# Weights in 512-column blocks, one folded layer norm, and attention in halves of the array, in an eight-core attention and mixture-of-experts kernel

### What does this kernel compute?

```python
x = x + attention(_layernorm(x), ctx)          # _layernorm and _ln: (x - mean) / sqrt(var + 1e-5)
x = x + moe(_layernorm(x))
def attention(h, cond):
    ln_out = _ln(h, ln_w, ln_b)                # a second norm right behind the first
    q  = _ln(_fp8_linear(ln_out, wq,  wq_scale,  q_in_scale), ...)    # clip(x / in_scale), round to bf16, then fp8
    k  = _ln(_fp8_linear(ln_out, wk,  wk_scale,  k_in_scale), ...)
    v  =     _fp8_linear(ln_out, wv,  wv_scale,  v_in_scale)
    core = _gqa(q, k, v)                       # softmax(q k / sqrt(128)) v, per sequence of 64 tokens
    qx = _ln(_fp8_linear(ln_out, wqx, wqx_scale, qx_in_scale), ...)
    kx, vx = split(cond @ w_kv_x.T);  kx = _ln(kx, ...)
    cat = concatenate([core, _gqa(qx, kx, vx)])
    return (_div_clamp_fp8(cat, proj_smooth) @ wproj.T) * (proj_in_scale * proj_w_scale)
```

### What was edited?

The weights of the attention are stored on the host in blocks of 512 columns with the rows of a partition side by side, loaded in twelve (and four) transfers, each with its own semaphore. The peaks of the four input scales, before a reduction over 0.5 MB of rows sent to all partitions, are made from `vec` by a transpose and a small matmul. The two layer norms become one with a changed gain and epsilon. Scores are written for each half of the output partitions, values for each half of the contracted rows, each half into its own bank. The values' second bank is now T_BANK[1], which the transposes of Q and of the probabilities use too. `VALUE_BANKS` names the two; V_BANK and S_BANK change places.

```diff
-ATTN_COLS = 6144
-QKV_AT = {TQ: 0, TK: 2048, TV: 3072, TX: 4096}
+def attn_block(j, blk):
+    return 4 * j + blk if j < 2 else 8 + 2 * (j - 2) + (blk - 1)
...
-        w_attn = sb("w_attn", [P, KC, ATTN_COLS], F16)
-        w_kv = sb("w_kv", [P, KC, 2048])
+        w_attn = sb("w_attn", [P, 12, KC, BLK], F16)
+        w_kv = sb("w_kv", [P, 2, 2, KC, BLK])
...
-        pT = sb("pT", [P, 4, 2, P])
+        pT = sb("pT", [P, 4, P])
...
-        P_BANK, T_BANK, S_BANK, V_BANK, H_BANK, Y_BANK = (0, 1), (2, 3), 4, 5, 6, 7
+        P_BANK, T_BANK, V_BANK, S_BANK, H_BANK, Y_BANK = (0, 1), (2, 3), 4, 5, 6, 7
...
-        def values_bank(t, half):
-            return bank[Y_BANK if half and t < 2 else V_BANK]
+        VALUE_BANKS = (T_BANK[1], V_BANK)
+        def value_head(lc):
+            return banks[:, T_BANK[1]:V_BANK + 1, 64 * lc:64 * lc + 64]
...
-            sp.dma_start(scale_rows[:, :, :], in_rows.rearrange("p (a n) -> p a n", a=4)).then_inc(s_rows, 16)
...
-            def load_attn(j, ty, src, c0, n):
-                at = QKV_AT[ty] + c0
-                pool.dma_start(w_attn[:, :, at:at + n], src[:, c0:c0 + n].rearrange("(c p) n -> p c n", p=P))\
-                    .then_inc(s_attn[j], 16)
+            def load_attn(j, blk):
+                i = attn_block(j, blk)
+                pool.dma_start(w_attn[:, i, :, :], w_blocks[i, :, :].rearrange("p (c n) -> p c n", c=KC)).then_inc(s_attn[i], 16)
...
-            load_attn(0, TK, wkT, 0, 512)
-            load_attn(0, TQ, wqT, 0, 1024)
+            load_attn(0, 0)
+            load_attn(0, 1)
...
-            load_attn(0, TV, wvT, 0, 512)
...
                 if (t, j) == (-1, 0):
                     made(pool.memset(eps_head[:, :, :], P * EPS))
+                    load_attn(0, 2)
+                    load_attn(0, 3)
                 if (t, j) == (-1, 1):
-                    load_self(1)
+                    for blk in range(4):
+                        load_attn(1, blk)
...
                 if has(t + 1) and j == 0:
-                    pool.wait_ge(ln1_step, by(6, t + 1, 2))
+                    pool.wait_ge(ln1_step, by(3, t + 1, 2))
                     pool.sem_inc(apart, 1)
-                    power(ln1_pow, ln_r[:, :], ln_mv[:, 1:2], 4, t + 1, 0)
-                if has(t + 1) and j == 1:
-                    pool.wait_ge(ln1_step, by(6, t + 1, 5))
-                    pool.sem_inc(apart, 1)
-                    power(ln1_pow, ln_r[:, :], ln_mv[:, 1:2], 4, t + 1, 2)
+                    power(ln1_pow, ln_r[:, :], ln_mv[:, 1:2], 2, t + 1, 0, 1.0 + EPS, EPS * EPS)
...
                     for i in range(4):
                         lc = 4 * half + i
-                        last = act.activation(cat[:, lc, :], values_bank(t, half)[:, i * P:i * P + P], ACT.Copy,
+                        last = act.activation(cat[:, lc, :].rearrange("p (b s) -> p b s", b=2), value_head(lc), ACT.Copy,
...
-                    act.activation(pT[0:64, :, 0, :], tb[0:64], ACT.Copy)
-                    act.activation(pT[64:128, :, 1, :], tb[64:128], ACT.Copy).then_inc(pT_ready, 1)
+                    act.activation(pT[:, :, :].rearrange("p g n -> p (g n)"), bank[T_BANK[1]][:, :], ACT.Copy).then_inc(pT_ready, 1)
...
             def peaks():
-                dve.wait_ge(s_rows, 16)
-                dve.tensor_reduce(in_peak[:, :], scale_rows[:, :, :], AX.X, ALU.max, apply_absolute_value=True).then_inc(tab_step, 1)
+                dve.wait_ge(s_vec, 16)
+                dve.tensor_reduce(in_abs[:, :], in_scales, AX.X, ALU.max, apply_absolute_value=True).then_inc(in_abs_ready, 1)
...
+                dve.wait_ge(abs_turned, 1)
+                dve.tensor_reduce(peak_row[:, :], bank[S_BANK][0:4, 0:P], AX.X, ALU.max).then_inc(tab_step, 1)
+                dve.wait_ge(tab_step, 2)
+                dve.tensor_copy(peak_rows[:, :], peak_row[:, :].broadcast_to([4, P])).then_inc(tab_step, 1)
...
-                    dve.tensor_scalar(yln[:, :], xin[:, :], ln_mv[:, 0:1], ln_r[:, :], ALU.subtract, ALU.mult).then_inc(ln1_step, 1)
-                    dve.tensor_scalar(zln[:, :], yln[:, :], ln_mv[:, 0:1], ln_r[:, :], ALU.subtract, ALU.mult).then_inc(ln1_step, 1)
-                    dve.bn_stats(ln_stat[:, :], yln[:, :]).then_inc(ln1_step, 1)
-                    dve.bn_aggr(ln_mv[:, :], ln_stat[:, :]).then_inc(ln1_step, 1)
+                    dve.tensor_scalar(zln[:, :], xin[:, :], ln_mv[:, 0:1], ln_r[:, :], ALU.subtract, ALU.mult).then_inc(ln1_step, 1)
...
                     elif blk == 1:
-                        pe.wait_ge(pT_ready, by(4, t3, j3 + 1))
+                        pe.wait_ge(cat_scaled, by(8, t3, 2 * j3 + 2))
...
-                        elif t == 0:
-                            pe.wait_ge(s_attn[j], 48)
...
+                        i = attn_block(j, blk)
+                        if t == 0:
+                            pe.wait_ge(s_attn[i], 16)
...
-                def values(half):
...
-                    for i in range(2):
-                        g = 2 * half + i
-                        last = nc.tensor.matmul(values_bank(t, half)[:, 256 * i:256 * i + 256], vals[:, j2, g * P:g * P + P],
-                                                pT[:, g, :, :].rearrange("p b (h s) -> p h b s", h=2),
-                                                start=True, stop=True)
+                def values():
...
+                    for g in range(4):
+                        for s in range(2):
+                            rows = slice(64 * s, 64 * s + 64)
+                            last = nc.tensor.matmul(bank[VALUE_BANKS[s]][:, P * g:P * g + P], vals[rows, j2, g * P:g * P + P],
+                                                    pT[rows, g, :], start=True, stop=True)
                     last.then_inc(pv_done, 1)
...
                     for g in range(4):
                         for bt in range(2):
-                            last = nc.tensor.matmul(bank[S_BANK][:, P * g + 64 * bt:P * g + 64 * bt + 64],
-                                                    qkT[:, 4 + 2 * g + bt, :],
-                                                    qkT[:, g, 64 * bt:64 * bt + 64], start=True, stop=True)
+                            for h in range(2):
+                                last = nc.tensor.matmul(bank[S_BANK][64 * h:64 * h + 64, P * g + 64 * bt:P * g + 64 * bt + 64],
+                                                        qkT[:, 4 + 2 * g + bt, 64 * h:64 * h + 64],
+                                                        qkT[:, g, 64 * bt:64 * bt + 64], start=True, stop=True)
                     last.then_inc(scores_done, 1)
...
```

More of the change, by code:

```diff
@@ L107, in bass_xattn_moe @@
         out_scale = sb("out_scale", [P, 1])
-        scale_rows = sb("scale_rows", [P, 4, H])
+        in_abs = sb("in_abs", [P, 4])
+        peak_row = sb("peak_row", [4, 1])
+        peak_rows = sb("peak_rows", [4, P])
         in_peak = sb("in_peak", [P, 4])
@@ L180, in bass_xattn_moe @@
         yout = sb("yout", [P, H])
-        bank = [es.enter_context(nc.psum_tensor(f"bank{i}", [P, 512], F32)) for i in range(8)]
-        P_BANK, T_BANK, S_BANK, V_BANK, H_BANK, Y_BANK = (0, 1), (2, 3), 4, 5, 6, 7
+        banks = es.enter_context(nc.psum_tensor("bank", [P, 8, 512], F32))
+        bank = [banks[:, i, :] for i in range(8)]
+        P_BANK, T_BANK, V_BANK, S_BANK, H_BANK, Y_BANK = (0, 1), (2, 3), 4, 5, 6, 7
         s_vec, s_wd, s_wg = sem("vec_in"), sem("wdown_in"), sem("wgate_in")
-        s_attn = [sem(f"wattn_in{j}") for j in range(4)]
-        s_wkv = [sem(f"wkv_in{j}") for j in range(2)]
+        s_attn = [sem(f"wattn_in{i}") for i in range(12)]
+        s_wkv = [sem(f"wkv_in{i}") for i in range(4)]
         s_wp = [sem(f"wproj_in{j}") for j in range(4)]
         s_up = sem("wup_in")
-        s_rows = sem("scale_rows_in")
+        in_abs_ready, abs_turned, peak_spread = sem("in_abs_ready"), sem("abs_turned"), sem("peak_spread")
         const_step = sem("const_step")
@@ L304, in _ @@
             sp.dma_start(xin[:, :], x[0:P, :]).then_inc(x_in, 16)
-            sp.dma_start(scale_rows[:, :, :], in_rows.rearrange("p (a n) -> p a n", a=4)).then_inc(s_rows, 16)
             sp.dma_start(vec[:, :], vecs).then_inc(s_vec, 16)
             def load_kv(h):
-                for c0 in (512 * h, 1024 + 512 * h):
-                    sp.dma_start(w_kv[:, :, c0:c0 + BLK], wkvT[:, c0:c0 + BLK].rearrange("(c p) n -> p c n", p=P))\
-                      .then_inc(s_wkv[h], 16)
+                for v in range(2):
+                    sp.dma_start(w_kv[:, h, v, :, :], kv_blocks[2 * h + v, :, :].rearrange("p (c n) -> p c n", c=KC))\
+                      .then_inc(s_wkv[2 * h + v], 16)
             sp.dma_start(cin[:, :], cond[0:P, :]).then_inc(c_in, 16)
@@ L343, in _ @@
             next_input(0)
-            sp.wait_ge(s_attn[0], 48)
-            sp.wait_ge(s_attn[1], 48)
+            sp.wait_ge(s_attn[3], 16)
             load_kv(0)
+            sp.wait_ge(s_attn[7], 16)
             load_kv(1)
@@ L415, in setup_later @@
```

(100 more changed lines are left out.)

56 lines of the change are left out of this document (20 added, 36 removed).

### What did one profiled run look like?

How to read it: one execution, slowest core, us unless ns; L and a number is a source line. 1 busy time by engine, 2 the same in 40 slices (tenths; PEclk the granted TensorE clock), 3 DMA queues, 4 the chain that set the end, 5 groups by cost and what they waited for, 6 DMA issues and landing times.

```text
span 310.9 us, 5546 instructions; the slowest of 8 cores (307.0 to 310.9 us)
## 1 busy us (share of the span) xinstructions
PE 262.2 (84%) x1684; PEld 202.2 (65%) x1684; DVE 231.3 (74%) x747; ACT 180.5 (58%) x422; POOL 167.8 (54%) x340
## 2 busy tenths in 40 slices
PE   0036678888868988899999999989999999999996
PEld 0012436556555765678878785868687868988995
DVE  5774857997987979999576989997566776766341
ACT  1102657947949775685756858595556776631310
POOL 5504999675836748491928446736527290323031
DMA  7999999995000030000000001000000000000000
GB/s 120 97 174 147 326 301 285 196 106 70 0 0 2 2 96 2 0 1 2 1 2 0 19 1 34 2 1 4 0 2 0 17 15 4 4 0 0 2 19 17
DMA packets 12797, 16.11 MB, mean 52 GB/s; under 512 B 1056, under 2 KB 9984, under 8 KB 12768
## 3 DMA queue, kind: packets, MB, share of 16 engines
q0 software_dynamic: 6336, 5.24, 14.2%
q1 hardware_dynamic: 6432, 10.51, 11.5%
HBM read 20.12 MB, written 0.52 MB: 66 GB/s over the span
## 4 chain that ended last, share of the span: by engine, by line
PE 37%; POOL 18%; DVE 14%; ACT 12%; issue 12%; DMA 5%; POOLq 0%; ACTq 0%; DVEq 0%
PE bank L1247 11%; PE bank L1332 6%; PE bank L1259 5%; DMA w_attn<-in_wvT 5%; POOL rstd L498 4%; PE bank L1206 4%; PE bank L1198 3%; DVE stats L821 3%; PE bank L1220 3%; ACT qkT L560 3%; ACT raw L568 3%; ACT raw L696 3%; POOL rstd L497 3%; POOL raw L504 2%; ACT cat L598 2%
## 5 line engine op out<-in xcount | busy, mean ns | idle before, releaser
L1206 PE MATMUL bank<-w_attn,xp 128*128 128x512 f16 x192 | 51.8, 397 | 14.6 <-DMA w_attn<-in_wvT 9.3
L462 POOL TENSOR_TENSOR act_ff<-gu,combs 128x256 f32<-128x256 f32 x28 | 20.9, 745 | 68.8 <-DVE gu L864 57.2
L1247 PE MATMUL bank<-xnT,w_up 128*128 128x128 f32 x448 | 54.2, 275 | 0.0
L1247 PEld LDWEIGHTS bank<-xnT,w_up 128*128 128x128 f32 x448 | 53.2, 192 | 0.8
L821 DVE BATCH_NORM_STATS2 stats<-raw 128x6 f32<-128x128 f32 x192 | 41.1, 278 | 9.4 <-ACT raw L568 9.4
L598 ACT ACTIVATE cat<-bank,inv_smooth 128x128 bf16<-128x128 f32 x128 | 36.3, 367 | 7.2 <-PE bank L1220 7.2
L568 ACT ACTIVATE raw<-bank 128x512 f32<-128x512 f32 x48 | 29.5, 616 | 18.7 <-PE bank L1206 12.3
L1206 PEld LDWEIGHTS bank<-w_attn,xp 128*128 128x128 f16 x192 | 18.4, 103 | 32.5 <-issue 16.5
L560 ACT ACTIVATE qkT<-bank,vec,ln_scale 128x512 f32<-128x512 f32 x48 | 38.5, 806 | 0.1
L1165 PEld LDWEIGHTS bank<-ident,raw 128*128 128x128 f32 x192 | 23.1, 141 | 20.7 <-DVE raw L831 7.7
L1332 PE MATMUL bank<-qkT 128*128 128x64 f32 x256 | 31.3, 275 | 4.8 <-ACT qkT L560 4.8
(11 more groups left out here) (132 smaller groups left out, 457.9 us busy)
## 6 DMA issues: line engine op xcount, KB each, us to landing
w_kv<-in_wkvT SPq DMA_DIRECT2D x4, 512.0 KB, 9.0
w_proj<-in_wprojT POOLq DMA_DIRECT2D x4, 512.0 KB, 18.8
w_up<-in_w1T SPq DMA_DIRECT2D x1, 1760.0 KB, 16.5
w_up<-in_w3T SPq DMA_DIRECT2D x1, 1760.0 KB, 21.1
w_down<-in_w SPq DMA_DIRECT2D x1, 1664.0 KB, 20.1
w_attn<-in_wqT POOLq DMA_DIRECT2D x2, 512.0 KB, 13.8
w_attn<-in_wqxT POOLq DMA_DIRECT2D x2, 512.0 KB, 21.5
xin<-in_x SPq DMA_DIRECT2D x4, 128.0 KB, 6.9
```

Source lines behind the costliest of these rows:

```text
L1206: last = nc.tensor.matmul(dst, xp[:, ty, part, c, :], w_attn[:, c, at:at + BLK], start=(c == 0 and part == 0), stop=(c == KC - 1 and part ...
L1247: last = nc.tensor.matmul(dst, w_up[:, w, c, at:at + P], xnT[:, fu % 2, c, :], start=(c == 0), stop=(c == KC - 1))
```

### How fast was the old version?

| what | before |
|---|---|
| median of 3 runs | 314.29 us |
| profiled execution: its own time, and its span | 312.77 us, 310.9 us |
| spans of the eight cores | 307.0 to 310.9 us |
| TensorE matmuls busy (PE) | 262.2 us, 84% |
| TensorE weight loads busy (PEld) | 202.2 us, 65% |
| VectorE (DVE), ScalarE (ACT), GpSimd (POOL) busy | 231.3, 180.5, 167.8 us |
| chain that ended last, by engine | PE 37%, POOL 18%, DVE 14%, ACT 12%, issue 12%, DMA 5% |

### Did it help?

The kernel now needs 4.9% less time.

| what | before | after |
|---|---|---|
| median, fastest and slowest run | 314.36 us (312.44 to 331.93, 4 runs) | 298.44 us (297.48 to 299.06, 4 runs) |
| ratio, 95% interval | | 0.951 (0.9454 to 0.9567) |
| profiled execution: its time, its span | 312.77, 310.9 us | 299.06, 297.3 us |
| spans of the eight cores | 307.0 to 310.9 us | 292.9 to 297.3 us |
| PE busy, PEld busy | 262.2, 202.2 us | 252.1, 183.9 us |

The change saves 16 us, 4.9%.

The account below looks back on a forecast made before the run. It took the wait for K, Q and V weights at the start, and TensorE's own work from about 85 us on, as the limits: 314.3 - 5 (start) - 12 (steady steps) = 297 us, between 286 and 307.

Parts of the forecast that it names:

- The start: First projection waits 9.04 us for K, Q and V weights; the last Q block should end 4 to 6 us earlier: 5 us.
- the input's share: Start: one statistics pass goes, the peak round trip over TensorE takes part back; quantized input about 1.5 us earlier.
- the end of Q's last block: Start: the last Q block of the projection should end 4 to 6 us earlier, counted as 5 us.
- Q's second block and V are issued later: Start, weight loads on GpSimd: issued later, but in longer rows and without the 0.5 MB of scale rows beside them.
- The steady steps: Scores and values in 16 steps: 24 us of TensorE time saved, about half reaching the end, 12 us.
- Half of TensorE's relief reaches the end: Steady steps: of 24 us of TensorE time about half, 12 us, reaches the end, since other chains are near.
- Values: Steady steps: two groups at 1.03 us become 1.0 us if halves overlap, 1.1 us a step, 17 us; otherwise 1.95 us.
- Scores: Steady steps: 1.90 us stays 1.9, or becomes 1.0 if column halves overlap; half of the overlap counted, 7 us.
- Which of the two counts at the end: Steady steps: 17 us of TensorE time from values and 7 us from scores, about half of the 24 reaching the end.
- The rival, 329 us: Scores at 119 ns per half-wide record, no overlap: 3.8 us a step, 20 us more at the end; slower: chance 0.07.

### Why was the prediction right?

The forecast was 297 us, from 5 us at the start and 12 us in the steady steps; the kernel took 298.44 us. The total and the split held. Several terms inside the split were mis-sized and made up for each other, so that the total is this near is in part luck.

**Main cause.** Two thirds of the 16 us come from scores and values in halves of TensorE's array. With both written over the whole array again, everything else kept, the kernel took 309.88 us, 11.1 us worse by ratios to the kernel before. The other third is the projection weights: with their loads and semaphores of before put back alone, and the scale rows' transfer with them, it took 303.88 us, 5.2 us worse. Together that is 16.3 us, all of the measured gain within its error. Each of the two is known to about 3 us. Between cores of like clock they are 10.2 and 6.0 us, against 14.6 in all (308.2 us before, 293.6 after). No gain is left over for the single copy of the probabilities, or for the folded norm at the end of the kernel, though ScalarE's busy time fell by 9.3 us; one of up to about 3 us isn't excluded.

**The start: 5 us, measured 5.2.** The bottleneck was named rightly: one semaphore for K, Q and V held TensorE until V had landed, at up to 20.44 us. It now starts at 10.75 to 11.24 us on every core. Two sizes were wrong. The first is the input's share, put at 1.5 us: Q's operands are complete at 14.07 us, 4.35 us earlier than the 18.42 us before. The forecast counted the second norm, but not that VectorE waited 2.31 us for the scale rows and then reduced them for 1.22 us ahead of the normalization. The second is the end of Q's last block, forecast 4 to 6 us earlier: ScalarE takes it up at 17.76 us instead of 25.75 on the slowest cores, 8.0 us earlier, and over all cores at 17.13 to 17.76 instead of 21.09 to 25.75. Of this about 5 us are seen at the end. Both limits sit at the start together: with the old loads the input for K was ready at 13.59 us and the weights held TensorE until 18.73 us, and with the new ones TensorE waits for the input. New loads with the old input weren't run; before, K's input was complete at 15.49 us on the slowest core, so by an estimate the projection would have started no earlier than that. That Q's second block and V are issued later did no harm: V had landed by 14.97 us, and TensorE ran through Q's second block without a wait.

**The steady steps: 12 us, measured 11.1.** "Half of TensorE's relief reaches the end" held: 26.4 us less in records, or 22.3 us counted from the start of each group to the next, and 11.1 us at the end, 42 or 50%. Between the first and the last scores, on a core with the full clock in both kernels, TensorE is busy 16.2 us less and the stretch is 8.6 us shorter; its idle time grows by 7.5 us. On the slowest cores the waits that grew most are those of the transposes for the `raw` that ScalarE normalizes (4.5 us from 77 to 257 us; none from 85 to 270 us before), GpSimd's `act_ff` (3.6 against 1.4) and VectorE's `xp` (2.9 against 1.3).

- *Values, 1.1 us a step forecast:* 0.90 measured, from 2.06 to 1.16 us. Overlap of the halves was the open point. With the same sixteen records over all 128 rows they took 1.95 us, so overlap is nearly the whole of it, and fewer columns alone bring 0.11 us of record time. The single records show the overlap: in halves they start in pairs 7 ns apart, a pair every 112 ns, where one record over all rows starts every 112 ns. The Trainium skill, TensorEngine Tiling (Array Packing), Key Properties, states that "Different tiles can execute LdWeights and Matmul in parallel"; the trace agrees, at a factor of 1.68 for two halves.
- *Scores, 0.9 us a step if halves overlap, of which half was counted:* 0.75 measured, from 1.90 to 1.15 us. The even split between overlap and none was too cautious. The single records tell overlap and cheaper narrow loads apart: before, a record over all 128 output partitions started every 112 ns; in halves both records of a pair start within 7 ns, and a pair follows every 58 ns. So the halves run together, which alone would leave the time as it was, and the narrower pair is done in about half of the time, which is the gain.
- *Which of the two counts at the end:* forecast 17 us of record time for the values and 7 for the scores. Undoing the scores alone costs 7 us by ratios. Undoing the values alone costs 0.4 us in one comparison and 2.9 us in the other, for the same 13 us of records. Between cores of like clock it is 4.5 us for the scores and 3.7 to 4.0 us for the values.

**What the forecast did not see.** Among cores granted a clock of 0.992 or more, the row halves of the values are worth 4.0 us (293.3 against 297.3 us on one chip), at the slowest core 2.7 us. With the halves the cores are granted a little less, 0.986 on average against 0.991, and, what counts more, a low stretch costs them more: 293.0 us at a clock of 1.000 becomes 295.1 us at 0.983, where with all rows 297.3 us becomes 297.9. There the low stretches lie ahead of 130 us; with halves 12 of 16 profiled cores have one behind that, in a part where TensorE is about 94% busy. What puts it there isn't shown.

**The rival, 329 us, did not come:** it had half-wide records at 119 ns each and no overlap. In the kernel after, 32 half-wide score records take 1.15 us, 36 ns each.

### What carries over to other kernels?

Where a matmul feeds zeros into half of its rows, or its weights are wider than its moving side, try it in two halves of the array with their outputs apart: this cut the f32 groups here by about 40%. Count on half of that at the end when other engines are close behind. Give every block of weights its own semaphore and look at what the input's own chain waits for: loads and input were two limits of nearly the same length here, and with the old loads the shorter input way left TensorE waiting on the slowest core until 18.73 us. When a relief of TensorE vanishes at the slowest core, compare cores of like granted clock before calling it worthless.

### What did the runs show of the hardware?

- Two halves of the array in f32 take 0.6 of the time of the whole: values 1.95 to 1.16 us for sixteen records, scores 1.90 to 1.15 us for the same product. The Trainium skill, TensorE: Matmul & The Clock Gate, Measured speedup vs the span model, has 2.38 for three column tiles of 32 and 512 moving columns; the two halves here, with 64 and 128 moving columns, give 1.65 and 1.68.
- A switch between whole and split groups costs about 0.09 us. From the last but one `w_kv` record to the first record of the values the trace has 0.96 us with row halves (first) and 0.86 us with all rows (second); the single records have 523 and 429 ns from the last `w_kv` record, in each of the eight such places on a core. On the way out 201 ns pass from the last record of the values to the next group with halves, and 112 ns without. The Trainium skill, TensorEngine Tiling (Array Packing), Key Properties, says that a change of mode drains TensorE; the trace agrees, at this price.

```profile
171.25 1.02 PE L1191 MATMUL bank<-w_kv,condT 128*128 128x512 f32 x2
172.21 0.38 PE L1212 MATMUL bank<-pT,vals 64*128 64x128 f32 x2
```

```profile
171.82 1.02 PE L1191 MATMUL bank<-w_kv,condT 128*128 128x512 f32 x2
172.68 0.27 PE L1211 MATMUL bank<-pT,vals 128*128 128x128 f32 x1
```

- A core's clock is its own: in one execution of the kernel after, cores of the same program had mean clocks from 0.977 to 1.000 and spans from 297.3 to 292.9 us.
